# Normalising the attended values between two halves of a slot's search levels, on VectorE

## The edit

On VectorE, `out_normalise` of the group before is no longer called at the head of slot r = 4, but in slot r = 3 in the midst of the search: the larger half of the slot's levels runs first (of one level, that one; of none, none), then the normalisation, then the rest of the levels. In the last phase the halving and splitting of the output weights (`weight_lo`) and a residual (`half_residual`) follow the search in a slot, so there they now come behind the normalisation. No other engine's program is touched.

```diff
@@ VectorE, phase2, for k in range(LAST): r, g = k % SC, k // SC @@
                     if at is not None and g > 0 and r == 3:
                         out_inverse(at, g - 1)
-                    if at is not None and g > 0 and r == 4:
-                        out_normalise(at, g - 1)
...
-                    search(COUNTS[NB if b is None else b][k])
+                    levels_here = COUNTS[NB if b is None else b][k]
+                    if at is not None and g > 0 and r == 3:
+                        search(levels_here - levels_here // 2)
+                        out_normalise(at, g - 1)
+                        levels_here //= 2
+                    search(levels_here)
```

## The computation

```python
def _L0_xattn_ref(latents, context, Wq, Wk, Wv, Wo):      # latents = layernorm(x)
    hidden = jnp.concatenate([context, latents], axis=1)  # 822 keys for each batch
    q = (latents @ Wq.T).reshape(b, q_len, H, HD)         # H 16, HD 96
    k = (hidden @ Wk.T).reshape(b, s_len, KV, HD)         # KV 4, so G = 4 heads share keys
    v = (hidden @ Wv.T).reshape(b, s_len, KV, HD)
    ...
    attn = softmax(q . k * scale)
    out = attn . v
    return out @ Wo.T
```

```python
_, topk_idx = jax.lax.top_k(cm, k)                        # k = 60
mask = jnp.zeros(...).at[b_idx, l_idx, topk_idx].set(1.0)
```

## The kernel as it stood

| | us |
|---|---|
| median of 3 runs | 2208.57 (2205.17 to 2209.43) |
| the profiled execution | 2213.31 |
| its span in the profile | 2211.4 |
| PE (TensorE matmul) busy | 2033.6 (92%) |
| DVE (VectorE) busy | 1688.1 (76%) |
| ACT (ScalarE) busy | 729.6 (33%) |
| POOL (GpSimd) busy | 686.4 (31%) |
| DVE L1816, a level's two counting passes, x640 | 521.7 |
| DVE L1911, a head's score maximum, x128 | 129.3, with 69.9 idle before it |

### Its profile

How to read it: one execution, slowest core, us unless ns; L and a number is a source line. 1 busy time by engine, 2 the same in 40 slices (tenths; PEclk the granted TensorE clock), 3 DMA queues, 4 the chain that set the end, 5 groups by cost and what they waited for, 6 DMA issues and landing times. The chain is left out here.

```text
span 2211.4 us, 32608 instructions
## 1 busy us (share of the span) xinstructions
PE 2033.6 (92%) x11700; PEld 1165.1 (53%) x11700; DVE 1688.1 (76%) x4501; ACT 729.6 (33%) x1473; POOL 686.4 (31%) x630
## 2 busy tenths in 40 slices
PE   6989999999999999999999999989979999998177
PEld 3555555555555555555555555545545555554023
DVE  7887797887888868978878878769577664566765
ACT  5222203224224223242232242223353332344681
POOL 4200203224224333242242242212243230233591
PEclk8999999999999999999999999999989999999588
DMA  6554435234324323342252232256243333332002
GB/s 270 190 198 158 148 95 152 70 73 135 72 65 132 77 77 117 75 136 84 62 147 61 70 104 77 54 204 207 87 134 113 107 133 138 112 119 91 1 0 119
DMA packets 143417, 246.88 MB, mean 112 GB/s; under 512 B 69602, under 2 KB 94306, under 8 KB 136802
## 3 DMA queue, kind: packets, MB, share of 16 engines
q1 hardware_dynamic: 138660, 236.75, 34.0%
q0 software_dynamic: 4608, 8.20, 1.5%
HBM read 208.60 MB, written 26.21 MB: 106 GB/s over the span
## 5 line engine op out<-in xcount | busy, mean ns | idle before, releaser
L1816 DVE TENSOR_SCALAR_CACHE_REDUCE over<-t,best 128x622 f16<-128x622 f32 x640 | 521.7, 852 | 0.9
L1312 PE MATMUL acc<-c,wkv 128*128 128x411 f16 x2304 | 428.6, 339 | 4.7 <-DMA c<-latent_split 3.7
L723 POOL TENSOR_TENSOR p<-p,p 128x400 f16<-128x400 f32 (+1 forms) x224 | 217.0, 969 | 676.8 <-ACT p L982 676.4
L1325 PE MATMUL acc<-wkv,c 128*128 128x384 f16 (+1 forms) x1920 | 345.4, 333 | 0.0
L980 ACT ACTIVATE p<-stp 128x400 f32<-128x400 f32 (+1 forms) x224 | 112.5, 502 | 651.4 <-PE stp L1386 648.6
L1312 PEld LDWEIGHTS acc<-c,wkv 128*128 128x128 f16 x2304 | 222.8, 98 | 183.2 <-issue 11.9
L1546 PE MATMUL acc<-y_tok,w_c 128*128 128x400 f16 x1536 | 269.2, 335 | 3.9 <-DVE w_c L1753 3.9
L1325 PEld LDWEIGHTS acc<-wkv,c 128*128 128x128 f16 (+1 forms) x1920 | 188.9, 101 | 130.5 <-issue 15.2
L1546 PEld LDWEIGHTS acc<-y_tok,w_c 128*128 128x128 f16 x1536 | 150.2, 98 | 117.2 <-DVE w_c L1753 5.1
L1911 DVE TENSOR_REDUCE head_max<-sco 100x1 f32<-100x822 f32 x128 | 129.3, 1010 | 69.9 <-PE sco L1366 69.4
L1251 PE MATMUL acc<-y,w 128*128 128x400 f16 x960 | 165.7, 336 | 7.6 <-DVE w L1753 6.8
(11 more groups left out here) (277 smaller groups left out, 2899.4 us busy)
## 6 DMA issues: line engine op xcount, KB each, us to landing
t<-ctx SPq DMA_DIRECT2D x64, 722.0 KB, 4.4
c<-ctx SPq DMA_DIRECT2D x128, 361.0 KB, 3.8
w_c<-w SPq DMA_DIRECT2D x32, 1024.0 KB, 4.8
w_a<-wo SPq DMA_DIRECT2D x32, 768.0 KB, 4.5
w<-wq SPq DMA_DIRECT2D x12, 1024.0 KB, 7.5
x<-x SPq DMA_DIRECT2D x4, 1600.0 KB, 11.8
latent_split<-y SPq DMA_DIRECT2D x2, 3200.0 KB, 15.4
out<-x SPq DMA_DIRECT2D x16, 400.0 KB, 2.6
```

The lines of the kernel that those rows point to most:

```text
L723: nc.gpsimd.tensor_tensor(p16[0:w, k % 4, 1, :], p32[0:w, k % 2, :], p16[0:w, k % 4, 0, :], ALU.subtract).then_inc(plo_done, 1)
L1312: mm = nc.tensor.matmul(acc[:, K_BANK[m] + h, 0:SH], wkv[:, l, j, m * P:(m + 1) * P], c16[:, r, j, half(h, SH)], start=(j == 0 and l == 0 ...
L1325: mm = nc.tensor.matmul(acc[0:w, V_BANK[n], 0:KD], c16[:, l, j, keys], wkv[:, r, j, KD:2 * KD], start=(j == 0 and (l, r) == (0, 0)), stop= ...
L1816: nc.vector.tensor_scalar(over[:, side, :], t32[:, 2 * (q % TR) + side, NQ:NC], lst[:, side, probe:probe + 1], None, ALU.is_gt, ALU.add, a ...
```

## Expected

TensorE was taken to bound the attention phases. At most 24.7 us of waits go, about 2 us return elsewhere: 2208.6 - 22 = 2187 us, 8 in 10 between 2182 and 2197.

## Measured

Run time went down by 1.4%.

| | before | after |
|---|---|---|
| median, us | 2209.0 (2205.17 to 2210.94, 4 runs) | 2178.86 (2177.07 to 2179.86, 4 runs) |
| ratio | | 0.9856, 95% interval 0.9843 to 0.987 |
| span of the profiled execution, us | 2211.4 | 2175.2 |
| PE busy, us | 2033.6 | 2022.3 |
| DVE busy, us | 1688.1 | 1691.6 |

The two profiled executions differ by 36.2 us; that of before was at 2213.31 us, above every other execution of that kernel, and that of after at 2177.07 us, the fastest of its own four.

What follows compares the result with a forecast made beforehand.

Steps and rivals of the forecast that it cites:

- TensorE sets the pace in these phases: Attention phases: TensorE busy for 697 of 719 us, VectorE for 589, at a granted clock of 0.99.
- The normalisation can run between the levels in time: Two-level slot: normalisation between the search levels would run 1098.61 to 1099.17, before TensorE's exact scores end; its 3.47 us wait goes.
- Which slots: Two-level slots only: 12 in groups 2 and 3 of six phases, nearly all 13 waits, plus two of the last phase.
- About 2 us would come back as waits elsewhere: Attention phases: about 2 us left for waits returning elsewhere, as VectorE has less idle time and runs further behind TensorE.
- The strongest way to a slower kernel: VectorE waits mid-search for spread inverses, up to 1 us in 14 slots; new waits exceed old by 7: 2216 us; chance 0.03.
- 24.7 us at most: Fourth head's scores: TensorE's 13 waits for VectorE's normalisation, 24.7 us in all, taken as the most to be won.

## Afterwards

### Why the kernel became faster than predicted

The main cause of the 30 us is that VectorE now normalises before the second search level of a slot, so that TensorE no longer stands at the head scores: its wait for the normalisation fell from 24.7 us in 13 stands (a stand is a time in which TensorE stands still ahead of those scores) to 0.4 us in 2. That it is 30 us and not the 22 forecast comes nearly all from TensorE's clock: behind the long stands it had run for some microseconds at the lower of its two levels (granted clock 0.50 to 0.76 over the next 3 us), and that went with the stands.

- **TensorE sets the pace in these phases: right.** It was busy 861 of 888 us there, and with the change 883 of 888. With 14 needless matmuls in six slots of the changed kernel this stretch grew by 13.7 us for 14.2 us of work.
- **The normalisation can run between the levels in time: right.** In the slot that the forecast worked out it now ends at 1077.67 us, and TensorE begins the head scores at 1077.81, right behind its exact scores and without a wait.
- **Which slots: right.** Twelve of the 13 waits lay in slots of two levels of groups 2 and 3, and all twelve went or shrank to 0.2 us. Moving group 3 alone left 7.8 us of waits, moving group 2 alone 17.4 us. The forecast read one such wait as about 2.5 us, a level less; group 3's were 2.2 to 3.5 us and group 2's 1.0 to 1.5. The two slots of the last phase that it counted in held none of the waits.
- **About 2 us would come back as waits elsewhere: nearly right.** TensorE's wait for score maxima at the sums' turn grew by 1.4 us (2.4 to 3.8). The strongest way to a slower kernel, VectorE standing in mid-search, did come: its wait for the spread inverses grew from 3.0 us in 8 times to 13.4 us in 10, and its longest, 5.6 us, is far above the 1 us each that was feared. But 9.2 us of it lie in the last phase, where 112 us behind 1455 us had TensorE busy for 106.68 us, against 107.06 in the same stretch before; TensorE paid at most 0.4 us for it.
- **The step that failed: "24.7 us at most".** The sum priced a stand by its length alone and took that as the most that could be won. It left out what the matmuls behind a stand cost; the mean clock of 0.99 over 719 us, which the forecast quoted, hides 7 us. The trace before had it already: 18 matmuls took 4.79 us behind the stand of 3.5 us and 3.11 us in the slot where the clock held, at a granted clock of 0.76 and 1.00. This was a term of some 7 to 9 us that I set at nothing. The medians leave 7 us (30.1 less the 24.3 us of waits that went, plus the 1.4 that came); moving group 3 alone leaves 9; and in the profiled pair TensorE's busy time fell by 11.3 us for the same matmuls, of which an estimate from the granted clock in windows of 3 us gives the low clock 8.6 us (10.3 before, 1.7 after).

The number that shows it was measured without touching VectorE's program at all. With the kernel before and 14 needless matmuls put into each of the six long stands, TensorE had 14.2 us more to do, and the kernel was 10.9 us faster (2199.87 us against 2210.73). The normalisation was still late, 4.8 us behind the spreading of the inverses in the mean of the six slots, against 5.3; the standing still was gone, and with it the low clock behind these slots. TensorE's busy time without the needless matmuls was 9.4 us less than before. The other 1 to 2 us of the gain go with the somewhat smaller lateness. Moving group 3 alone, where the long stands are, brought 26.0 us for 16.9 us of waits. Moving group 2 alone, whose stands are 1.0 to 1.5 us and have no low clock behind them, brought 4.0 us for 7.3 us of waits: in that kernel group 3's stands stayed, and in its profiled execution the low clock took 15.4 us by the same estimate and not 10.3, a part of it behind a wait of 1.36 us elsewhere, while TensorE's busy time rose by 3.4 us. Whether the shifted times brought that or luck wasn't shown.

In the traces, 18 matmuls of 384 columns take 3.11 us at clock 1.00; without the last one's own 0.33 us that is one every 0.164 us. At clock 0.50, behind the last of the long stands, 15 of them began between 1259.46 and 1263.9 us, one every 0.32 us. The Trainium skill, "TensorE: Matmul & The Clock Gate", section "Back-to-back issue gap", gives the isolated gap between two matmuls in nanoseconds as the columns over 1.2 at the lower level, and over 2.4 plus 2.5 ns at the upper; an estimate by that page for 384 columns is 320 and 162.5 ns, and the trace agrees at both levels. The same page, section "HAM oscillation — how this bites in real kernels", describes a kernel in which waits between short bursts of matmuls send the array back to the lower clock, so that each burst begins cold; here the trace shows the same with a wait for VectorE in place of one for a DMA, behind five of the six long stands (2.2 to 3.5 us).

What stays open is which stands lose the clock. The eight of 3.0 us and more, in the kernel before and in the one with group 2 alone moved, all lost it. Of the four of 2.2 and 2.3 us two did: in the kernel before that of 2.2 us lost it and that of 2.3 kept it, in the other it was the reverse. And length is not all: the waits of 1.2 to 1.4 us at the sums' turn had a low clock behind them in five of nine cases over the six traces (in the changed kernel one of two), while all of group 2's stands of 1.0 to 1.5 us kept 1.00. Such luck also moves the time from run to run: of 14 executions of the kernel before, the fastest (2204.98 us) had a mean granted clock of 0.963 and the slowest (2212.91 us) one of 0.959, and 0.004 of 2211 us is 9 us. That this is the whole of the difference between the profiled pair (36.2 us) and the medians (30.1 us) wasn't shown. Nor is it known why the needless matmuls cost the changed kernel 8.7 us in the median and not 14.

### What to carry to other kernels

Before pricing a wait of the engine that sets the pace, look at the granted clock and at the spacing of the matmuls right behind it: here the long stands, 17 us in sum, cost half as much again as they lasted, so the longest stands should go first. A short one is no guarantee: most waits of 1.0 to 1.5 us here cost only their length, but some drew a stretch of low clock of about 1.7 us. A mean clock of 0.99 over a long stretch doesn't show any of this. A small operation that another engine waits for should stand between the pieces of a divisible background task (here search levels) as soon as its input is there, not behind all of them. If a stand can't be removed, filling it with needless matmuls can be tried; it gained here, and cost time where no stand was left.

### What was not expected of the hardware

The kernel with 84 matmuls more and a normalisation nearly as late was 0.5% faster (ratio 0.9951, 0.9935 to 0.9966). After stands of 2.2 to 3.5 us on TensorE the granted clock was 0.50 to 0.76 over the next 3 us in five of six cases, and it was 1.00 after each of six stands of 1.0 to 1.5 us. But in the changed kernel it was 0.74 over the 3 us behind a wait of 1.20 us at the sums' turn.
